# A small vision tower on one core: routing's gathers, flags and base rows moved to later steps

## The diff under test

Group k's gathers enter two turns later, at `AT_ROUTE + 5`, which puts them behind the row sums of group k+1; the filler between them is ten products in one turn where it was eight in each of two turns. Ranking ends with the one-hots, after eight operations. The three operations that make the flags move into `bases`, which runs one turn later; for the last group it runs in the tail, once the row indices are made. `gt9` and `eq9` get two buffers. ScalarE runs one Sin activation ahead of the tail, and GpSimd's indexed read stands behind both rounds of its loop.

```diff
-            3, 2, 3, 2, 1, 2, [3, 2, 2, 3], 2, 5, 2, 11
+            3, 2, 3, 2, 1, 2, [3, 2, 2, 3], 2, 5, 2, 8
...
-        tw9, p9, gt9, eq9 = (cut(arena_a, at, [R, n9, S]) for _ in range(4))
+        tw9, p9 = (cut(arena_a, at, [R, n9, S]) for _ in range(2))
+        gt9, eq9 = (cut(arena_a, at, [R, 2, n9, S]) for _ in range(2))
...
# GpSimd, tail
-                if i == 0:
-                    pool.wait_ge(s["t_row"], 2)
-                    pool.wait_ge(s["stored"], 2 * 16 * T)
-                    g.indirect_dma_start(t_b, None, out, bass.IndirectOffsetOnAxis(t_idx[:, 0:1], 0)
-                                         ).then_inc(s["t_base"], 16)
+            pool.wait_ge(s["t_row"], 2)
+            pool.wait_ge(s["stored"], 2 * 16 * T)
+            g.indirect_dma_start(t_b, None, out, bass.IndirectOffsetOnAxis(t_idx[:, 0:1], 0)).then_inc(s["t_base"], 16)
...
# VectorE, end of rank9, and bases
-                l(v.tensor_tensor(eq, eq, gt, ALU.add))
+
+            def bases(k):
+
+                a, b = ROUTED[k]
+                n = b - a
+                eq = eq9[:, k % 2, 0:n, :]
+                l = link(dve, "flag", 3 * k)
+                l(v.tensor_tensor(eq, eq, gt9[:, k % 2, 0:n, :], ALU.add))
                 l(v.tensor_reduce(ge9[:, 0:n], eq, AX.X, ALU.add))
-                l(v.tensor_scalar(flag9[:, k % 2, 0:n], ge9[:, 0:n], KSEL - 0.5, None, ALU.is_gt))
-
-            def bases(k):
-
-                a, b = ROUTED[k]
-                dve.wait_ge(s["rank9"], N_RANK9 * (k + 1))
+                l(v.tensor_scalar(flag9[:, 0:n], ge9[:, 0:n], KSEL - 0.5, None, ALU.is_gt))
...
-                  (whole(token_weights), AT_ROUTE + 1), (whole(rank9), AT_ROUTE + 2), (whole(bases), AT_ROUTE + 3),
+                  (whole(token_weights), AT_ROUTE + 1), (whole(rank9), AT_ROUTE + 2), (whole(bases), AT_ROUTE + 4, T - 1),
...
# VectorE, tail, behind t_idx
+            bases(len(ROUTED) - 1)
...
# ScalarE, ahead of the tail
+            a.activation(gam[:, 0:1], mhalf[:], ACT.Sin)
...
# TensorE
-                  (pv7, AT_ATT1 + 4), (tq, AT_QKV + 3), (whole(G9), AT_ROUTE + 2), (whole(gathers), AT_ROUTE + 3),
-                  (lambda n: keep_warm(8), AT_ROUTE + T, 2),
+                  (pv7, AT_ATT1 + 4), (tq, AT_QKV + 3), (whole(G9), AT_ROUTE + 2), (lambda n: keep_warm(10), AT_ROUTE + T, 1),
+                  (whole(gathers), AT_ROUTE + 5),
```

More of the change, by code:

```diff
@@ L263, in vit_tower @@
             qm7 kb vm7 S7 smx7 ex7 sum7 pn7 pt7 PT7 pv7 oT7 op7 h7
-            rw tw G9 rank9 acc base aug t_row t_base t_scat
+            rw tw G9 rank9 acc flag base aug t_row t_base t_scat
             tv sc t_ang t_sin t_hn t_T t_hnT t_next t_qkv t_v t_rot t_sub
@@ L357, in vit_tower @@
         n9 = max(b - a for a, b in ROUTED)
-        tw9, p9, gt9, eq9 = (cut(arena_a, at, [R, n9, S]) for _ in range(4))
-        own9, rank9_, ge9 = (cut(arena_a, at, [R, n9]) for _ in range(3))
-        flag9 = cut(arena_a, at, [R, 2, n9])
+        tw9, p9 = (cut(arena_a, at, [R, n9, S]) for _ in range(2))
+        gt9, eq9 = (cut(arena_a, at, [R, 2, n9, S]) for _ in range(2))
+        own9, rank9_, ge9, flag9 = (cut(arena_a, at, [R, n9]) for _ in range(4))
         oh9 = cut(arena_a, at, [R, T, W3])
@@ L836, in rank9 @@
                 G = ps[0:R, 4, 0:n * S].rearrange("p (n s) -> p n s", n=n)
-                p, gt, eq = p9[:, 0:n, :], gt9[:, 0:n, :], eq9[:, 0:n, :]
+                p, gt, eq = p9[:, 0:n, :], gt9[:, k % 2, 0:n, :], eq9[:, k % 2, 0:n, :]
                 own = spread(own9[:, 0:n], 2, [R, n, S])
@@ L849, in rank9 @@
                 l(v.tensor_tensor(oh9[:, a:b, :], slots, spread(rank9_[:, 0:n], 2, [R, n, W3]), ALU.is_equal), False)
-                l(v.tensor_tensor(eq, eq, gt, ALU.add))
-                l(v.tensor_reduce(ge9[:, 0:n], eq, AX.X, ALU.add))
-                l(v.tensor_scalar(flag9[:, k % 2, 0:n], ge9[:, 0:n], KSEL - 0.5, None, ALU.is_gt))
             def bases(k):
                 a, b = ROUTED[k]
-                dve.wait_ge(s["rank9"], N_RANK9 * (k + 1))
+                n = b - a
+                eq = eq9[:, k % 2, 0:n, :]
+                l = link(dve, "flag", 3 * k)
+                l(v.tensor_tensor(eq, eq, gt9[:, k % 2, 0:n, :], ALU.add))
+                l(v.tensor_reduce(ge9[:, 0:n], eq, AX.X, ALU.add))
+                l(v.tensor_scalar(flag9[:, 0:n], ge9[:, 0:n], KSEL - 0.5, None, ALU.is_gt))
                 for t in range(a, b):
-                    v.scalar_tensor_tensor(h[:, t, :], xa[:, t, 0:D], flag9[:, k % 2, t - a:t - a + 1], h[:, t, :], ALU.mult,
+                    v.scalar_tensor_tensor(h[:, t, :], xa[:, t, 0:D], flag9[:, t - a:t - a + 1], h[:, t, :], ALU.mult,
                                            ALU.add).then_inc(s["base"], 1)
```

## The computation

```python
def _L1_ffn_ref(x, attention_mask, position_ids, router_w, ...):
    b, s, d = x.shape
    weights = (x @ router_w)[..., 0] + router_b[0]
    k = int(CAP * s)                                   # 4 of 37 rows
    topv, topi = jax.lax.top_k(weights, k)
    thr = topv[:, -1]
    sel_mask = (weights > thr[:, None]).astype(x.dtype)
    kc = k - 1
    sel_idx = jnp.sort(topi[:, :kc], axis=1)
    x_sel = x[bidx, sel_idx]
    ...                                                # attention and gelu layer on x_sel
    proc = x2 * w_sel[..., None]
    out = jnp.zeros_like(x).at[bidx, sel_idx].set(proc)
    return out + x * (1.0 - sel_mask)[..., None]
...
h = h + _L1_ffn_ref(_layernorm(h, axis=-1), ...)
```

## Baseline

| | before |
|---|---|
| median of 3 runs | 352.83 us |
| profiled execution, its own time | 349.44 us |
| its span | 346.5 us |
| mean granted TensorE clock | 0.961 |
| PE busy | 310.3 us (90%) |
| DVE busy | 236.0 us (68%) |
| POOL busy | 175.1 us (51%) |
| ACT busy | 151.4 us (44%) |
| chain that ended last | PE 49%, DVE 27%, POOL 12%, issue 6%, ACT 4% |

### Its profile

The page is one execution under the profiler, slowest core; times in us unless marked ns, Lnnn a source line. Parts: engine busy times, 40 slices in busy tenths (PEclk is TensorE's granted clock), DMA queues, the critical chain, the costliest instruction groups (busy, mean ns, idle before and its releaser), DMA issues.

```text
span 346.5 us, 7378 instructions
## 1 busy us (share of the span) xinstructions
PE 310.3 (90%) x2649; PEld 247.9 (72%) x2649; DVE 236.0 (68%) x636; ACT 151.4 (44%) x400; POOL 175.1 (51%) x281
## 2 busy tenths in 40 slices
PE   8897998989789988989999999999999988858965
PEld 8675887768667766879988566667777856537754
DVE  2969699358986687847775436756656897976820
ACT  3225775233134344835554444565666643210330
POOL 0488877329552246614463434686766648410021
PEclk9999999599899999999999899999999998969999
DMA  7999500000030000000000012111111112181000
GB/s 218 259 314 275 138 4 2 13 1 2 0 123 0 2 3 0 3 0 2 3 1 2 13 42 56 37 39 41 43 39 45 41 28 68 40 274 34 0 11 11
DMA packets 16984, 19.29 MB, mean 56 GB/s; under 512 B 4457, under 2 KB 14263, under 8 KB 16950
## 3 DMA queue, kind: packets, MB, share of 16 engines
q1 hardware_dynamic: 16854, 18.64, 19.3%
q0 software_dynamic: 96, 0.20, 0.2%
HBM read 16.25 MB, written 2.56 MB: 54 GB/s over the span
## 4 chain that ended last, share of the span: by engine, by line
PE 49%; DVE 27%; POOL 12%; issue 6%; ACT 4%; DMA 1%; SPq 0%; DVEq 0%; POOLq 0%; ACTq 0%
PE ps L1444 6%; PE ps L1416 5%; PE ps L1472 3%; PE ps L1402 3%; PE ps L1373 3%; POOL rs L488 3%; PE ps L1345 3%; PE ps L1447 3%; PE ps L1162 3%; PE ps L1490 2%; PE ps L1296 2%; PE ps L1210 1%; POOL arena_a L577 1%; POOL rs L487 1%; DMA vec<-in_vectors 1%
## 5 line engine op out<-in xcount | busy, mean ns | idle before, releaser
L487 POOL TENSOR_SCALAR rs<-mv 111x1 f32<-111x1 f32 x66 | 18.0, 273 | 83.5 <-DVE mv L625 67.7
L488 POOL TENSOR_TENSOR rs<-rs,mhalf 111x1 f32<-111x1 f32 x66 | 39.8, 603 | 5.5
L1210 PE MATMUL ps<-folded,arena_a 128*111 128x256 f32 x132 | 30.4, 380 | 0.0
L801 DVE TENSOR_TENSOR arena_a<-ps,cst 111x512 f32<-111x512 f32 x11 | 7.6, 691 | 30.3 <-PE ps L1447 30.3
L577 POOL TENSOR_TENSOR arena_a<-arena_a 111x512 f32<-111x512 f32 x11 | 13.9, 1267 | 25.3 <-DVE arena_a L804 25.3
L554 POOL TENSOR_TENSOR h<-h,row 111x256 f32<-111x256 f32 x33 | 26.0, 790 | 0.0
L1210 PEld LDWEIGHTS ps<-folded,arena_a 128*111 128x111 f32 x132 | 22.3, 176 | 4.4
L1402 PE MATMUL ps<-xhi,w1q 128*128 128x224 f32 (+1 forms) x96 | 22.8, 283 | 2.2 <-ACT hhi L1086 1.7
L772 DVE TENSOR_TENSOR h<-ps,h 111x256 f32<-111x256 f32 x33 | 13.8, 419 | 15.4 <-PE ps L1416 7.6
L1444 PE MATMUL ps<-wqkv,arena_a 128*111 128x512 f32 x44 | 23.1, 650 | 0.0
L1119 ACT ACTIVATE early<-ps,cst 128x111 f32<-128x111 f32 x88 | 22.8, 388 | 0.0
(11 more groups left out here) (245 smaller groups left out, 834.8 us busy)
## 6 DMA issues: line engine op xcount, KB each, us to landing
arena_a<-in_patches SPq DMA_DIRECT2D x10, 336.0 KB, 9.9
wide<-v_hbm SPq DMA_DIRECT2D x22, 96.0 KB
v_hbm<-v SPq DMA_DIRECT2D x11, 96.0 KB, 1.7
wide<-in_W1T SPq DMA_DIRECT2D x1, 1024.0 KB, 12.1
wide<-in_W2T SPq DMA_DIRECT2D x1, 1024.0 KB, 15.7
wide<-in_w1f SPq DMA_DIRECT2D x1, 1024.0 KB, 5.9
wide<-in_w2f SPq DMA_DIRECT2D x1, 1024.0 KB, 8.3
out<-h SPq DMA_DIRECT2D x10, 96.0 KB
```

The source lines that it names most:

```text
L487: l(g.tensor_scalar(rs[:, t, 0:1], mv[:, t, 1:2], LN_EPS, None, ALU.add))
L488: l(g.tensor_tensor(rs[:, t, 1:2], rs[:, t, 0:1], mhalf[0:R, :], ALU.pow), shift)
L1210: last = m_.matmul(ps[0:R, 2 + t % 2, 0:D], pT[:, t % 2, c, 0:R], gW[:, c, :], start=(c == 0), stop=(c == PC - 1))
```

## A guess before measuring

The prediction took a chain hopping between TensorE and VectorE to bound the kernel where the change acts. Gains of 4.8 us at routing's end and 0.8 us for the sine table, about 5.6 us, off about 351 gave 345.5 us, range 340.5 to 350.

## Timing with the edit

Faster: a run takes 0.52% less time than it did.

Over 21 executions of each kernel the changed one took 346.71 us (343.17 to 351.97) and the kernel before 349.42 us (346.28 to 353.33). The ratio is 0.9948 (95% interval 0.9925 to 0.9972): about 1.8 us of some 348, where 5.6 us had been forecast; the two medians are 2.7 us apart. The ratio leaves slow executions out, and both profiled executions of the changed kernel, of 351.97 and 351.32 us, lie well above its median, with TensorE at half clock in earlier stages too; so what follows compares stretches inside the traces and not whole spans.

What follows compares the result with a forecast made beforehand.

Steps and rivals of the forecast that it cites:

- The gathers queued behind the last row sums shorten routing's end: End of routing: row sums start as soon as VectorE delivers; selected rows leave PSUM at about 312.4, not 317.20, gaining 4.8 us.
- Three flag operations no longer stand ahead of the last row sums' operand: End of routing, VectorE: about 0.8 us of flag operations leave the path, so the operand is written near 307.5 to 308.
- The clock would stay up behind the filler: End of routing, TensorE: gathers need about 1.8 us, 3.64 halved, if the clock stays up.
- The last group's base rows, their store and the indexed read stay hidden in the tail: Tail: base rows move into VectorE's wait; their store and the read behind it were expected to stay hidden.
- The sine table load: Before the tail: the load of 1.28 us leaves the path; about 0.8 us counts, since VectorE has other work for part.
- The starting point: Whole kernel: the gain is taken off about 351 us, with earlier executions lying between 347.5 and 352.9 us.

## Review

### Why the forecast gain of 5.6 us came out as 1.8 us

**The main cause.** The change moved the three flag operations of each group out of its ranking, to just ahead of its base rows, and the base rows a turn later. That cost 3.8 us of the 5.6 us that the rest of the change brought (both from the ratios below, of some 348 us). In the kernel before, group 0's base rows ran on VectorE while GpSimd had only short operations, and took 1.27 us. In the changed kernel the three flag operations and the base rows ran beside GpSimd's products of 1.18 and 1.55 us: the last flag operation took 1.16 us (0.17 us at 309.21 us, where GpSimd stood idle), the base rows 2.52 us. Behind them the softmax of the last tile came late, TensorE idled 2.20 us until 300.75, and at about 300.7 us its clock fell to 0.50, that is 1.2 GHz. From the first group's ranking to the last tile's residual the kernel needed 31.73 us where it had needed 28.55. With the flags back in the ranking and the base rows in their old turn, and all the rest of the change kept, this stretch was 28.60 us and the kernel took 342.85 us, 0.9838 of the kernel before (0.9777 to 0.9900), where the full change gave 0.9948 (0.9925 to 0.9972). With only the ranking part changed the kernel took 354.20 us, 1.0191 of the one before (1.0125 to 1.0257), and with only the gathers moved 344.78 us, 0.9892 (0.9831 to 0.9953). With the base rows alone back in their old turn, and the flags still just ahead of them, the loss stayed: 32.05 us and 0.9982 (0.9958 to 1.0006). So the base rows' turn isn't the cause by itself; that the flags' place alone would be is argued, since no run has the flags back and the base rows late.

The Trainium skill, on the page "SBUF — State Buffer" in the section "SBUF: two separate sides", says that VectorE and GpSimd share a pair of SBUF ports as an exclusive lock, that a VectorE operation in a two-port mode, or with two SBUF inputs against a GpSimd operation that reads SBUF, needs it, and that the loser waits for the whole of the other's instruction. The trace agrees in the times: the flag operation of 1.16 us began 0.05 us after a GpSimd product of 1.18 us and ended with it, and the first base row, 1.73 us long, ended 0.28 us after the product of 1.55 us had. Which mode the flag operation ran in, the trace doesn't show.

**Step by step.**

- *The gathers queued behind the last row sums shorten routing's end.* Right, and a little oversized: 4.8 us forecast between the last residual and the copy of the gathered rows, 3.97 measured (14.10 to 10.13 us), of which the gathers' move alone gives 3.81.
- *Three flag operations no longer stand ahead of the last row sums' operand, worth 0.8 us.* This is the step that failed. They were counted at the end of routing alone, where the forecast took them off the path. They had been followed through no earlier group. There they stand in front of the base rows, and both run beside GpSimd's long products: 3.18 us lost over that stretch, which the forecast had put at nothing. At the end of routing itself the step held: the operand was written 4.75 us behind the last residual, where it had been 5.58 us.
- *The clock would stay up behind the filler.* Wrong in the profiled execution. TensorE had idled 2.20 us from 298.55 us, well before that filler, and group 1's gathers, at 310.92, took 3.53 us where group 0's, at full clock, took 1.84. So the filler behind them ran late and delayed the last row sums: their operand was written at 315.54 us and they ran at 316.53.
- *The last group's base rows, their store and the indexed read stay hidden in the tail.* Right: with the flags put back, the part from the copy of the gathered rows to the end was 28.6 us, shorter than before (29.3) by about the sine table's share. That these base rows leave routing's end brought nothing measurable: 10.30 us with them in the tail, 10.29 us without.
- *The sine table load, 0.8 us of 1.28 on the path.* Right in size: 4.97 us became 4.16 us from the copy to the first product with the sines, and with the flags put back 0.7 to 0.8 us reached the end (28.6 us against 29.3 before and 29.4 with the gathers alone moved). In the two profiled executions of the changed kernel the end gained nothing: in the first, TensorE was at half clock from about 334.7 to 338.5 us (four products of the output projection took 1.59 us against 1.10). Why the clock fell just there is left open. The Trainium skill's page "ScalarE: Activation LUTs", section "What ACT_TABLE_LOAD costs", has 1283 ns for the load, as the trace does, and another 1380 ns of draining, of which the trace shows nothing: in the kernel before a copy ended at 320.43 us, the load ran from 320.45 to 321.73, and the sine began at 321.74.
- *The starting point.* The forecast counted from 351 us, since two of three early executions had taken 352.8 and 352.9; the median of 21 was 349.42. That error of 1.6 us went the other way from the one in the gain, so 346.71 us came out near the 345.5 forecast although the forecast gain was three times that of the ratio and twice that of the medians. The nearness is luck.

The sum is of the right size: 3.97 us won at routing's end, 3.18 lost ahead of it and 0.8 us for the sine table make 1.6 us, against 1.8 by the ratio and 2.7 by the medians. The traces behind it are of single executions, and in those of the changed kernel the 0.8 us of the tail were lost again. Filler put into TensorE's 2.20 us wait kept the clock at full there, and the profiled execution still needed 31.06 us from the first ranking to the last residual; but the median stayed at 346.28 us and half clock turned up elsewhere in that trace. So how the 3.18 us divide between VectorE's lateness and TensorE's clock isn't settled.

### What to carry to other kernels

Before moving an operation in a schedule of in-order engines, follow it through every repetition and not only through the last one, and look at what the other engines run at its new place. Here a VectorE operation such as a flag or a base row took 0.2 to 0.4 us in a gap of GpSimd's, and up to 1.7 us beside one of its products of 1.2 to 1.6 us. When a change bundles several moves, time each alone: here one gave 1.1%, another took 1.9%, and the bundle looked like half a per cent.

### What the runs showed of the hardware

- A VectorE operation on three numbers a row took 1.16 us beside a GpSimd product of 1.18 us, against 0.17 us alone. Not every operation is held up: a TENSOR_REDUCE of 111 numbers a row took 0.27 us at 300.86 us, in the middle of a GpSimd product of 1.57 us, as it does beside nothing.
- A TensorE wait of 2.2 us was followed by half clock of quite different lengths: 13.6 us in the changed kernel, and 3.4 us with the gathers alone moved, where TensorE had waited 2.15 us and then ran the scores of a tile in 3.27 us instead of 1.79. The fall doesn't always come at the wait's end either: with the base rows back in their old turn it came 0.5 us into a wait of 2.10 us. What the 3.4 us cost isn't shown, since the kernel before has as much half clock between its first ranking and its last residual.
- Over the 21 executions of the changed kernel, which ran from 343.17 to 351.97 us, the mean granted clock ran from 0.965 down to 0.929: the scatter goes with the clock.
